# An attention pass over edges: three chunks ahead, wider products, finished rows written by ScalarE

## The edit

Rows are turned three chunks ahead and queries formed two ahead, with more buffers, and the order of operations in each engine's loop is another. The three products of a row come from one 192-column product; for the source rows the bias rides in a 65th row of ones. The three kinds of product lie in four PSUM banks of one tile, which VectorE and ScalarE read with one instruction each. The row numbers are flipped by one product of four columns. The tile of turned weights shares a bank with the rows turned back. ScalarE writes the finished rows by eight copies with a scale per row; VectorE only stores the eight roots. The load of the destination rows is four transfers with the tiles in flipped order.

```diff
-    GB, KB, OB, BB = 4, 4, 4, 3
-    LAG = 6
+    GB, KB, OB, TB = 6, 6, 4, 4
+    LAG = 7
...
-        xs = sb("x1_src_turned", [H, 3, CW])
-        cat = sb("w_own_turned", [P, 3, CW])
+        xs = sb("x1_src_turned", [H + 1, TB, CW])
+        cat = sb("w_own_turned", [P, TB, CW])
...
+        xr = sb("x2_rows", [P, OB, 2 * CT, H])
+        root_z = sb("root_z", [P, 2, 2 * CT])
+        rootz_r = sem("root_z_ready")
...
-        bhq = sb("bias_hq", [65, CT, 2, H], BF16)
+        bown = sb("bias_own", [65, 2, 3, H], BF16)
+        wsrc = sb("w_src_biased", [H + 1, 3, H])
...
-        pT, pKV, pQS, pB, pW, pHQo, pHQs, pP = (ps(n, [P, 512]) for n in ("pT", "pKV", "pQS", "pB", "pW", "pHQo", "pHQs", "pP"))
+        pT, pKV, pQS, pB = (ps(n, [P, 512]) for n in ("pT", "pKV", "pQS", "pB"))
+        pO = ps("pO", [P, 4, 512])
+        prods = pO[:, :, 0:2 * 3 * H].rearrange("p b (t w) -> p b t w", t=2)
+        by_bank = lambda ap: ap.rearrange("p (b t) h -> p b t h", b=4)
+        over_h = lambda col: col.rearrange("p (b t) -> p b t", b=4).unsqueeze(3).to_broadcast([P, 4, 2, H])
...
-        FIRST, LAST = -2, CHUNKS + 2
+        FIRST, LAST = -3, CHUNKS + 2
...
-                sp.dma_start(cs[:, i % GB, :, W:W + H],
-                             g["x1_slots"][asc(i) * CW:(asc(i) + 1) * CW, :].rearrange("(p t) w -> p t w", t=CT)[:, :, XC]).then_inc(own_in[i % GB], 16)
+                slots = g["x1_slots"][asc(i) * CW:(asc(i) + 1) * CW, :].rearrange("(p t) w -> p t w", t=CT)
+                for t in range(CT):
+                    sp.dma_start(cs[:, i % GB, CT - 1 - t, W:W + H], slots[:, t, XC]).then_inc(own_in[i % GB], 16)
 
...
-            for n in range(0, CHUNKS + 3):
-                if chunk(n + 3):
-                    load_own(n + 3)
-                    load_keep(n + 3)
+            for n in range(-1, CHUNKS + 3):
+                if chunk(n + 5):
+                    load_own(n + 5)
+                    load_keep(n + 5)
...
-                for t in range(CT):
-                    r = CT - 1 - t
-                    last = pe.matmul(pT[:, r * P:(r + 1) * P], cs[:, b, t, 2:W + H], flip[:, :], start=True, stop=True)
+                for r in range(CT):
+                    last = pe.matmul(pT[:, r * P:(r + 1) * P], cs[:, b, r, 2:W + H], flip[:, :], start=True, stop=True)
                 last.then_inc(turned, 1)
 
...
                 if i >= 1:
-                    pe.wait_ge(wvn_r, i)
+                    pe.wait_ge(wc_r, i)
                 for t in range(CT):
                     pe.transpose(pB[:, t * WZ:(t + 1) * WZ], run[:, i % 2, t * P:(t + 1) * P], ident[0:WZ, 0:WZ])
-                for t in range(CT):
-                    r = CT - 1 - t
-                    last = pe.matmul(pB[:, CT * WZ + r:CT * WZ + r + 1], flip[:, :], cs[:, i % GB, t, 0:1], start=True, stop=True)
-                last.then_inc(back_r, 1)
+                pe.matmul(pB[:, CT * WZ:CT * WZ + CT], flip[:, :], cs[:, i % GB, :, 0:1].rearrange("p t a -> p (t a)"), start=True, stop=True).then_inc(back_r, 1)
 
...
-                pe.matmul(pKV[:, :], g["w_vk"][:, :], xs[:, i % 3, :], start=True, stop=True).then_inc(kv_r, 1)
+                pe.matmul(pKV[:, :], g["w_vk"][:, :], xs[0:H, i % TB, :], start=True, stop=True).then_inc(kv_r, 1)
...
             def turn_w(i):
                 pe.wait_ge(wvn_r, i + 1)
-                if i >= 1:
-                    pe.wait_ge(wc_r, i)
                 for t in range(CT):
-                    last = pe.transpose(pW[0:H, t * P:(t + 1) * P], wvn[:, t, :], ident[:, :])
+                    last = pe.transpose(pB[0:H, t * P:(t + 1) * P], wvn[:, t, :], ident[:, :])
                 last.then_inc(wt_r, 1)
 
             def score(i):
@@ -1324,50 +1323,45 @@
             def products_src(i):
                 if i >= 1:
                     pe.wait_ge(zc_r, i)
-                pe.matmul(pHQs[:, :], g["ones3"][:, :], bhq[:, :, :, :].rearrange("p t k h -> p (t k h)"), start=True, stop=False)
-                pe.matmul(pP[:, :], g["ones3"][:, :], g["b3_parts"][:, :, :].rearrange("p n h -> p (n h)"), start=True, stop=False)
                 for t in range(CT):
-                    pe.matmul(pHQs[:, t * P:(t + 1) * P], xs[:, i % 3, t * P:(t + 1) * P],
-                              wf[0:H, 0:2, :].rearrange("p k h -> p (k h)"), start=False, stop=t == CT - 1)
-                for t in range(CT):
-                    last = pe.matmul(pP[:, (CT + t) * H:(CT + t + 1) * H], xs[:, i % 3, t * P:(t + 1) * P], wf[0:H, 2, :], start=False, stop=False)
+                    last = pe.matmul(pO[:, 2 + t // 2, t % 2 * 3 * H:(t % 2 + 1) * 3 * H], xs[:, i % TB, t * P:(t + 1) * P],
+                                     wsrc[:, :, :].rearrange("p k h -> p (k h)"), start=True, stop=True)
                 last.then_inc(src_r, 1)
 
             def products_own(i):
-                pe.matmul(pHQo[:, :], g["ones3"][:, :], bhq[:, :, :, :].rearrange("p t k h -> p (t k h)"), start=True, stop=False)
+                for b in range(2):
+                    pe.matmul(pO[:, b, 0:2 * 3 * H], g["ones3"][:, :], bown[:, :, :, :].rearrange("p t k h -> p (t k h)"), start=True, stop=False)
                 pe.wait_ge(wc_r, i + 1)
                 for t in range(CT):
-                    pe.matmul(pHQo[:, t * P:(t + 1) * P], cat[:, i % 3, t * P:(t + 1) * P],
-                              wmix[:, 0:2, :].rearrange("p k h -> p (k h)"), start=False, stop=t == CT - 1)
-                for t in range(CT):
-                    last = pe.matmul(pP[:, t * H:(t + 1) * H], cat[:, i % 3, t * P:(t + 1) * P], wmix[:, 2, :], start=False, stop=t == CT - 1)
+                    last = pe.matmul(pO[:, t // 2, t % 2 * 3 * H:(t % 2 + 1) * 3 * H], cat[:, i % TB, t * P:(t + 1) * P],
+                                     wmix[:, :, :].rearrange("p k h -> p (k h)"), start=False, stop=t % 2 == 1)
                 last.then_inc(ownp_r, 1)
 
...
             words = 0
             for n in range(FIRST, LAST):
-                if chunk(n + 2):
-                    turn(n + 2, n)
+                if chunk(n + 1):
+                    score(n + 1)
                 if chunk(n):
                     back(n)
-                if chunk(n + 1):
-                    keys_and_values(n + 1)
-                    queries(n + 1)
+                if chunk(n + 3):
+                    turn(n + 3, n)
+                if chunk(n):
+                    products_src(n)
+                    turn_w(n)
+                if chunk(n + 2):
+                    keys_and_values(n + 2)
+                    queries(n + 2)
+                if chunk(n):
+                    products_own(n)
                 if asked(n - 1):
                     pe.wait_ge(s_turn, words + 1)
-                    done = min(max(n + 3, 0), CHUNKS)
+                    done = min(max(n + 4, 0), CHUNKS)
                     if done > 0:
                         pe.wait_ge(xs_r, done)
                         pe.wait_ge(own_r, done)
                     turn_words(pe, pT, bufs[order[words]], ident[:, :], s_word)
                     words += 1
-                if chunk(n):
-                    turn_w(n)
-                if chunk(n + 1):
-                    score(n + 1)
-                if chunk(n):
-                    products_src(n)
-                    products_own(n)
             pe.wait_ge(s_out2, 1)
...
         def _(act):
             def square_h(i):
                 act.wait_ge(src_r, i + 1)
+                act.wait_ge(ownp_r, i + 1)
                 act.wait_ge(root.variance_ready, i)
-                act.activation(hsq[:, CT:2 * CT, :], tiled(pHQs[:, :], CT)[:, :, 0:H], ACT.Square).then_inc(hsq_r, 1)
-                act.wait_ge(ownp_r, i + 1)
-                act.activation(hsq[:, 0:CT, :], tiled(pHQo[:, :], CT)[:, :, 0:H], ACT.Square).then_inc(hsq_r, 1)
+                act.activation(by_bank(hsq[:, :, :]), prods[:, :, :, 0:H], ACT.Square).then_inc(hsq_r, 1)
+
+            def finish(i):
+                act.wait_ge(rootz_r, i + 1)
+                act.wait_ge(zc_r, i + 1)
+                if i >= OB:
+                    act.wait_ge(sent[i % OB], 64 * (i // OB))
+                    act.wait_ge(xo_out[i % OB], 16 * (i // OB))
+                    act.wait_ge(xb_out[i % OB], 16 * (i // OB))
+                for k in range(2 * CT):
+                    last = act.activation(xr[:, i % OB, k, :], zc[:, i % 2, k, :], ACT.Copy, scale=root_z[:, i % 2, k:k + 1])
+                last.then_inc(rows_r, 1)
 
             def copy_src(i):
                 act.wait_ge(turned, i + 1)
...
                 if chunk(n - 1):
                     square_h(n - 1)
-                if chunk(n + 2):
-                    copy_src(n + 2)
-                if chunk(n + 1):
-                    bias_q(n + 1)
                 if 0 <= n - 1 <= CHUNKS:
                     root.root(act, n)
+                if chunk(n + 1):
+                    exponent(n + 1)
+                if chunk(n + 3):
+                    copy_src(n + 3)
```

(139 more changed lines are left out.)

## The computation

```python
q = (feats @ Wq + bq).reshape(n, H, D)
k = (feats @ Wk + bk).reshape(n, H, D)
v = (feats @ Wv + bv).reshape(n, H, D)
score = jnp.exp(jnp.clip(jnp.sum(k[src] * q[dst], axis=-1) / SCALE, -5.0, 5.0))
wv = segment_sum(v[src] * score[..., None], dst)
z = segment_sum(score, dst)
o = (wv / (z[..., None] + 1.0)).reshape(n, OH) @ Wo + bo
h = feats @ Wf + bf + o
out = h + layernorm(h) * gamma + beta     # then x = layernorm(x + out)
```

## Baseline

| what | value |
|---|---|
| time, median of 3 runs | 4562.02 us (4558.85 to 4568.04) |
| the profiled execution's own time | 4564.32 us |
| its span in the profile | 4562.5 us |
| TensorE (PE) busy | 2730.9 us, 60% |
| weight loads (PEld) busy | 2010.4 us, 44% |
| VectorE (DVE) busy | 2661.0 us, 58% |
| ScalarE (ACT) busy | 1534.4 us, 34% |
| GpSimd (POOL) busy | 2570.1 us, 56% |

### Its profile

The page is one execution under the profiler, slowest core; times in us unless marked ns, Lnnn a source line. Parts: engine busy times, 40 slices in busy tenths (PEclk is TensorE's granted clock), DMA queues, the critical chain, the costliest instruction groups (busy, mean ns, idle before and its releaser), DMA issues. The chain is left out here.

```text
span 4562.5 us, 45054 instructions
## 1 busy us (share of the span) xinstructions
PE 2730.9 (60%) x13470; PEld 2010.4 (44%) x13470; DVE 2661.0 (58%) x5649; ACT 1534.4 (34%) x2721; POOL 2570.1 (56%) x2554
## 2 busy tenths in 40 slices
PE   0677777776666665888888667777322224542222
PEld 0355455544333333666666566666322223432221
DVE  6444444444333336777765557767599997853333
ACT  0354555553444442343343334444222221210000
POOL 0344444443666653555545367776577766767777
PEclk9899999996555555676677589999655555555555
DMA  1244444442111112222222134343467665721111
GB/s 31 84 145 145 164 145 144 151 166 80 51 52 51 51 43 58 55 53 54 54 57 54 34 120 125 118 126 118 153 214 238 220 225 181 232 83 37 37 37 31
DMA packets 253907, 481.10 MB, mean 105 GB/s; under 512 B 92352, under 2 KB 139712, under 8 KB 240610
## 3 DMA queue, kind: packets, MB, share of 16 engines
q1 hardware_dynamic: 167712, 376.49, 24.0%
q0 software_dynamic: 81536, 100.77, 9.1%
q10 hardware_dynamic: 4418, 0.97, 0.1%
HBM read 276.10 MB, written 204.95 MB: 105 GB/s over the span
## 5 line engine op out<-in xcount | busy, mean ns | idle before, releaser
L2040 POOL DMA_INDIRECT h_rows<-H,src_row x392 | 377.6, 963 | 174.0 <-issue 110.6
L664 POOL DMA_INDIRECT ends<-in_norm_x,dst_edge x196 | 188.7, 963 | 442.0 <-DMA messages<-ends 395.9
L1246 POOL DMA_INDIRECT XA<-x_own,scat_down_x x196 | 234.4, 1196 | 241.6 <-DVE x_src L1566 188.4
L2084 PE MATMUL pT<-ident,h_scaled 128*64 128x128 f32 x392 | 104.1, 421 | 429.5 <-DVE h_scaled L2238 429.3
L690 POOL DMA_INDIRECT T<-x_rows,scat_dst x196 | 213.3, 1088 | 213.4 <-DVE x_rows L1069 167.1
L1238 POOL DMA_INDIRECT src_own_rows<-T,src_slot x196 | 188.1, 960 | 232.7 <-PE pB L1295 180.2
L2098 PE MATMUL pW<-w_biased,running 65*128 65x64 f32 x1176 | 278.4, 419 | 47.5 <-DVE running L2230 44.6
L2098 PEld LDWEIGHTS pW<-w_biased,running 65*128 65x128 f32 x1176 | 265.2, 331 | 84.4 <-DVE running L2230 81.8
L1693 POOL DMA_INDIRECT XA<-sum_rows,scat_src x196 | 225.8, 1152 | 129.3 <-ACT sum_rows L1802 84.1
L2084 PE MATMUL pT<-ident,x_src 128*64 128x128 f32 x196 | 52.0, 421 | 398.3 <-DVE x_src L2257 398.3
L2084 PEld LDWEIGHTS pT<-ident,h_scaled 128*64 128x64 f32 x392 | 57.5, 170 | 450.8 <-DVE h_scaled L2238 443.7
(11 more groups left out here) (407 smaller groups left out, 8394.8 us busy)
## 6 DMA issues: line engine op xcount, KB each, us to landing
XA<-fill_tile SPq DMA_DIRECT2D x50, 1024.0 KB
x_and_sum<-XA SPq DMA_DIRECT2D x50, 1024.0 KB, 4.8
T<-y SPq DMA_DIRECT2D x50, 528.0 KB
x_tile<-T SPq DMA_DIRECT2D x50, 528.0 KB
x_turned<-in_x_turned SPq DMA_DIRECT2D x50, 512.0 KB
X2B<-y SPq DMA_DIRECT2D x50, 512.0 KB, 2.9
x_dense<-X2B SPq DMA_DIRECT2D x50, 512.0 KB, 6.3
out<-y SPq DMA_DIRECT2D x50, 512.0 KB, 4.9
```

Of the source, the lines that this page charges most:

```text
L664: pool.indirect_dma_start(ends[:, b, t, ND:XS], None, g["in"]["norm_x"], bass.IndirectOffsetOnAxis(g["dst_edge"][:, col], 0)).then_inc(got ...
L1246: pool.indirect_dma_start(halves(g["XA2"]), bass.IndirectOffsetOnAxis(g["scat_down_x"][:, col], 0), xo[:, b, t, :], None, bounds_check=2 * ...
L2040: pool.indirect_dma_start(hs[:, b, t, :], None, H12[k], bass.IndirectOffsetOnAxis(g["src_row"][:, col], 0)).then_inc(got_h[k][b], 16)
L2084: last = pe.transpose(pT[m % 2][0:H, t * P:(t + 1) * P], src[:, c % 2, t, :], g["ident"][:, :])
```

## Measured

The kernel now needs 3.1% less time.

The changed kernel takes 4422.83 us, the median of 4 runs (4418.93 to 4428.26), against 4562.76 us for the kernel before, 4 runs (4558.85 to 4568.04). The ratio is 0.9693, with a 95% interval of 0.9677 to 0.971: 140 us less. The forecast was 4400 us, between 4350 and 4475.

What follows compares the result with a forecast made beforehand. No engine is full; order closes the 17.07 us loop, VectorE idling 5.39 us for TensorE's turned rows. At 13.6 us on average, 3.5 us off 49 chunks, 170 us, less about 10 us filling: 4400 us, 8 in 10 between 4350 and 4475.

Steps and rivals of the forecast that it cites:

- one more stage of filling: Ahead of the attention loop: the change was to add about 10 us, taken off the 170 us gained in the loop.
- the narrow passes: TensorE's 64-column passes in the attention loop: 88.4 + 88.6 us lost over the loop, 3.6 us a chunk.
- so the scan no longer waits for products: Attention loop: rows turned three chunks ahead were to end VectorE's 5.39 us idle time for TensorE's turned rows.
- ScalarE's copies as free: ScalarE's queue: eight small copies a chunk, about 2 us by 383 ns for 256 columns, on an engine busy 40%.
- the periods: Attention loop, now 17.07 us a chunk: some 12.5 us without the sort, 13.5 to 15 with it, 13.6 on average.
- The floor on GpSimd: Attention loop: eight indirect transfers, 8.5 us busy, need some 11 us a chunk with gaps, a floor close below.
- The way to a slower end: ScalarE's copies ahead of the next squares, with the sort's turns: period near 17 us, 4580 us; slower had chance 0.05.

## Review

### Why the prediction was right, and where it was wrong

**The main cause.** The kernel is faster because the products are wider and fewer: with the 192-column products alone, in the old order and with VectorE writing the rows, the kernel took 4429.5 us, 130 us below the kernel before; the whole change is 140 us below. In the kernel before TensorE's products close the loop: they start when VectorE has centred the rows, and all that feeds the next chunk stands behind them. Between that start and the scan of the next own rows, the kernel before needed 10.03 us and the one with wide products alone 6.94 us; the rest of the loop stayed at 7.0 us. Over the source rows the products of 128 and of 64 columns took 3.6 us a chunk in the kernel before, and those of 192 columns take 2.7 us: eight passes of 64 columns took nearly as long as eight of 128 (1.80 and 2.08 us). The bias products left out give 1.0 us more, and 0.6 us come from the turn of the next rows, which runs at the full clock behind the shorter products and ran at half of it before. Put on top of the new order instead, with the copies on ScalarE, the wide products brought 90 us (from 50 us below the kernel before to 140), so they are the larger part whichever comes first.

**Right: time and side, the time partly by luck.** The forecast was 4400 us with a range from 4350 to 4475; 4422.8 us were measured. Its sum was 170 us off the loop less 10 us for one more stage of filling. In the profiled executions the loop, from the first centred rows to the last, lost 146.8 us. The filling cost 0.2 us (the first centred rows come at 1794.3 us instead of 1794.1), but the code behind the loop, which is the same, took 1964.6 us instead of 1954.0. So the 10 us set aside for something that did not come stand against 10.6 us that the prediction did not have. Four other kernels, all variants of the change, took 1952 to 1957 us behind the loop; the 10.6 us were not followed further.

**Wrong: what carries it.** The prediction counted the narrow passes as busy time of TensorE, an engine that it called not full. Its reason for the shorter loop was that the new order turns rows three chunks ahead, "so the scan no longer waits for products". The step that failed is to take a wait that goes away for time gained. With the new order but the old products the scan's idle time fell from 180 us to 1.6 us over the loop, and yet the kernel took 4509.3 us, only 50 us below the kernel before: VectorE waited 166 us for the biased queries instead, whose product now stands behind the source products. On top of the wide products the order, with its buffers and the one product of the row numbers, is worth 32 us (4429.5 us in the old order; 4397.3 us, 162 us below the kernel before, in the new one with the rows on VectorE).

**Wrong: ScalarE's copies as free.** They were put at about 2 us a chunk "on an engine busy 40%"; the size is right (2.02 us) and the cost is not nothing. With VectorE writing the rows again the kernel took 4397.3 us. ScalarE's part of the change thus costs 22 us, and the whole is 130 + 32 - 22 = 140 us. The copies stand ahead of the squares in ScalarE's queue, and in the late chunks, those behind the sort, they end 0.5 us behind the own products on which the squares wait. VectorE has a gap of 2 us at the very place where its two row products were. The late chunks take 13.11 us with the copies and 11.95 without, more than those 0.5 us. The rest goes with the clock: without the copies TensorE idles some 2.1 us instead of 2.9 ahead of the source products, and in every second chunk these start at the full clock. Their eight passes then take 1.57 us, not 2.3 to 2.9, TensorE needs 6.4 us instead of 8.1 to the end of the own products, and the distance is 11.07 us.

**Mis-sized: the periods.** The average was forecast at 13.6 us a chunk; it is 13.91 (667.6 us over 48 distances). With the sort, 13.5 to 15 us were forecast and 14.53 measured. Without it, 12.5 were forecast and 13.11 measured. The prediction had durations of the kernel before alone, in which keys and queries ran at the full clock, 1.1 us. Behind the new idle time they run at half of it and take 2.07 us, the turn of the weighted values takes 1.06 instead of 0.63 us. With seven extra products that keep TensorE busy in that gap, the kernel took 4355.3 us, 64 us below the change, the late chunks 11.56 us. That the lower clock is on the path is thus shown; how much of those 64 us each product gives is not taken apart. The Trainium skill, in "TensorE: Matmul & The Clock Gate", Part 1, says that "the default state is throttled, and activity releases the throttle", with 1.2 and 2.4 GHz as the two states. The trace agrees: in stretches of 1 us the granted clock reads 0.50 or 1.00, and lies between only where it changes; it falls behind idle time and rises again while TensorE works.

**The floor on GpSimd.** Its eight transfers were put at some 11 us a chunk. In a late chunk of the changed kernel they take 10.2 us from the start of the first to the end of the last, and GpSimd then waits 3.2 us for the finished rows. So it does not bound the loop.

**The way to a slower end** was a new loop as long as the old, closed by ScalarE's copies ahead of the squares. VectorE does wait 1.2 us a late chunk for the squares, 0.5 us of it for the copies, but the wide products, in the old order, cut the loop by 3 us. With the seven extra products the copies count for more: in a late chunk the own products end at 2274.53 us and the squares start at 2276.40, when the copies end. The extra products together with the rows on VectorE were not run.

### What to carry to other kernels

When an engine waits at the end of a loop that runs through several engines, look for the longest piece of serial work in the loop and shorten that, even if the engine that does it is not full over the whole loop. A new order that removes the wait only shows the next one, as long as that piece stays. Moving work to an idle engine is free only if it doesn't stand in that engine's queue ahead of something on the path; compare it with the gap that the busy engine has at the same place. And price TensorE's work at the clock that it will have behind the new gaps, not at the one that it had.

### What was not expected of the hardware

- Extra work made the kernel faster: 7 products a chunk that nobody reads, 112.6 us of TensorE in all, brought 64 us.
- After TensorE had idled for 2.88 us the granted clock fell to 0.50 just as work began again; with TensorE busy all the time it read 1.00 again some 6.8 us later. In the kernel before it fell in a gap of 1.35 us, which followed 1.07 us of work and a gap of 1.55 us, and read 1.00 again some 10.2 us later.
- Behind gaps of the same length the clock fell at different times: with the rows on VectorE the late chunks took 12.75 and 11.07 us in turn, with 2.40 and 1.57 us for the same eight passes behind a gap of 2.11 and 2.12 us. The first eight ran mostly at 0.50 (2336 to 2337 us), the second at 1.00 (2348 to 2349 us), and the clock fell as they ended.
- Eight passes of 64, 128 and 192 columns took 1.80, 2.08 and 2.93 us at a granted clock of 0.50.
- ScalarE's copy of 64 columns took 334 ns in the mean and eight of them 2.02 us; one instruction over 512 columns took 0.63 us (the squares of the centred rows).
